# Attention over sorted edges: segment maxima on 72 (head, tile) rows, the one-hot on ScalarE, one table for sums and denominators

## The diff under test

- The scores are laid out as 72 rows, 9 per head: 8 tiles and one spare. Two masked reductions find the maxima of the first and last segment of each tile; two scans over one row of 72 join the tiles, and two scans over 72 rows of 128 edges do what those of 8 rows of 1,024 did. The masks are made in the first stage and loaded per batch.
- The one-hot comes from ScalarE: eight Abs of (iota - target) and one Relu of 1 minus that.
- Sums and denominators lie in one tensor, so that one addition and one rescale serve both.
- The probabilities for the product with v are read from PSUM; the forward scan stays in PSUM. The weights of q and k are reordered, so that the 16 terms of a head lie side by side.
- All engines have a new order: the one-hot is made a batch ahead, and the scores are used a batch later.

The core of the added lines (what they replace is in the kernel above):

```diff
+        self.masks = nc.dram_tensor("masks", [TILES + 1, 4 * P], BF, kind="Internal").ap()
+        self.row_pens = nc.dram_tensor("row_pens", [2, TILES], FP, kind="Internal").ap()
...
+            nc.vector.tensor_scalar(masks[:, :, 0, :], begins, -BIG, None, ALU.mult).then_inc(pens_ready, 1)
...
+            nc.vector.tensor_scalar(masks[:, :, 2, :], in_tiles(f[:, 0, :]), 1.0, BIG, ALU.subtract, ALU.mult).then_inc(pens_ready, 1)
...
+            by_dim = lambda ap: ap[:, 0:2 * D].rearrange("p (t d h) -> p t h d", t=2, h=HEADS)
+            by_head = lambda ap: ap[:, 0:2 * D].rearrange("p (t h d) -> p t h d", t=2, h=HEADS)
+            for t in range(2):
...
+                if on(3):
+                    c, par = s - 3, (m - 3) % 2
+                    wait(sp, backward_done, c - 1)
+                    tiles = bass.ds(8 * c, 8)
+                    sp.dma_start(masks[:, par, :, :],
+                                 mem.masks[bass.ds(8 * c, 9), :].unsqueeze(0).to_broadcast([HEADS, 9, 4 * P])).then_inc(masks_loaded[par], 16)
+                    for n in range(2):
+                        sp.dma_start(per_head(row_pens[:, par, n, :])[:, :, 1:9],
+                                     mem.row_pens[n:n + 1, tiles].unsqueeze(1).to_broadcast([1, HEADS, 8])).then_inc(masks_loaded[par], 16)
...
+                    dve.sem_inc(max_steps, 1)
+                    for n in range(2):
+                        nc.vector.tensor_tensor_reduce(masked[:, n, :], ps_score, masks[:, par, 2 + n, :], 1.0, -BIG,
+                                                       ALU.add, ALU.max, tops[:, n:n + 1]).then_inc(tops_ready, 1)
...
+                        nc.vector.tensor_reduce(by_tile(score[:, m2 % 2, :])[:, 4 * g:4 * g + 4, :],
+                                                prod[:, g, :].rearrange("e (k h d) -> e k h d", k=4, h=HEADS),
+                                                AX.X, ALU.add).then_inc(score_ready, 1)
...
+                    dve.wait_ge(rows_ps, c + 1)
+                    nc.vector.tensor_tensor_scan(before[:, par, :], row_pens[:, par, 0, :], ps_tails[:, 0:row], -FAR,
+                                                 ALU.add, ALU.max).then_inc(rows_ready, 1)
+                    nc.vector.tensor_tensor_scan(after[:, 0:row][:, ::-1], row_pens[:, par, 1, ::-1], ps_heads[:, 0:row][:, ::-1], -FAR,
+                                                 ALU.add, ALU.max).then_inc(rows_ready, 1)
...
+                    dve.wait_ge(columns_ps, c + 1)
+                    nc.vector.tensor_tensor_scan(ps_forward, masks[:, par, 0, :], ps_score, ps_before,
+                                                 ALU.add, ALU.max).then_inc(forward_done, 1)
+                    dve.wait_ge(forward_done, c + 1)
+                    wait(dve, ref_ps, c)
+                    nc.vector.tensor_tensor_scan(refs[:, ::-1], masks[:, par, 1, ::-1], ps_forward[:, ::-1], ps_after,
+                                                 ALU.add, ALU.max).then_inc(backward_done, 1)
+                if on(3):
+                    dve.wait_ge(ref_ps, c + 1)
+                    wait(dve, p_ready, 2 * c)
+                    nc.vector.tensor_tensor(below[:, :].rearrange("e (k h) -> e k h", h=HEADS), by_tile(score[:, par, :]), by_tile(ps_ref),
+                                            ALU.subtract).then_inc(below_ready, 1)
                 if on(4):
...
+                    node = mem.sums[:, :, bass.ds(first, 1)]
+                    dve.wait_ge(alpha_ready, 2 * (b + 1))
+                    wait(dve, added, 8 * b)
+                    nc.vector.tensor_tensor(node, node, alpha[:, m % 2, :].unsqueeze(2), ALU.mult).then_inc(rescaled, 1)
...
+                        window = mem.sums[:, :, bass.ds(first, P)]
+                        nc.vector.tensor_tensor(window, window, pair_win, ALU.add).then_inc(added, 8)
...
+                        p = ps_p[:, 4 * g:4 * g + 4, :].unsqueeze(2).to_broadcast([P, 4, DH, HEADS])
+                        nc.vector.tensor_tensor(pv[:, par, 4 * g:4 * g + 4, 0:D].rearrange("e k (d h) -> e k d h", h=HEADS),
                                                 kv[:, slot:slot + 4, D:2 * D].rearrange("e k (d h) -> e k d h", h=HEADS), p,
                                                 ALU.mult).then_inc(pv_ready, 1)
...
+                    nc.tensor.transpose(ps_score, score[:, par, :], mem.ident[:, :]).then_inc(score_ps, 1)
...
+                    nc.tensor.transpose(ps_tails[:, 1:1 + row], tops[:, 1:2], mem.ident[0:row, 0:row])
+                    nc.tensor.matmul(per_head(ps_tails[:, 0:row])[:, :, 0], mem.ones[0:1, 0:1], per_head(before[:, 1 - par, :])[:, :, 8],
+                                     start=True, stop=True).then_inc(rows_ps, 1)
+                if on(1):
...
                     targets_to_edges(0)
+                if on(3):
+                    pe.wait_ge(rows_ready, 2 * (c + 1))
+                    pe.sem_inc(column_steps, 1)
+                    nc.tensor.transpose(ps_before, before[:, par, :], mem.ident[0:1, 0:1])
+                    nc.tensor.transpose(ps_after, after[:, 2:2 + row], mem.ident[0:1, 0:1]).then_inc(columns_ps, 1)
...
+                    wait(pe, pv_ready, 2 * c)
+                    pe.sem_inc(column_steps, 1)
+                    nc.tensor.matmul(ps_gap, per_head(after[:, 0:row])[:, :, 1], mem.ones[0:1, 0:1], start=True, stop=False)
+                    nc.tensor.matmul(ps_gap, per_head(before[:, par, :])[:, :, 0], minus_one[0:1, 0:1],
+                                     start=False, stop=True).then_inc(gap_ps, 1)
...
+                if on(1):
                     targets_to_edges(1)
+                if on(3):
+                    pe.wait_ge(gap_ready, c + 1)
+                    nc.tensor.matmul(ps_wide_gap, mem.expand[:, :], gap[:, :], start=True, stop=True).then_inc(wide_gap_ps, 1)
+                    pe.wait_ge(backward_done, c + 1)
+                    pe.wait_ge(alpha_ready, 2 * (c + 1))
+                    nc.tensor.transpose(ps_ref, refs[:, :], mem.ident[0:row, 0:row]).then_inc(ref_ps, 1)
...
+                if on(1):
...
+                    act.wait_ge(total_ps, b + 1)
+                    wait(act, windows_ready, 8 * b)
+                    nc.scalar.copy(total[:, :], ps_total[:, 0:wide]).then_inc(total_copied, 1)
...
+                    act.wait_ge(gap_ps, c + 1)
+                    wait(act, alpha_ready, 2 * c)
+                    nc.scalar.activation(gap[:, :], ps_gap, ACT.Relu).then_inc(gap_ready, 1)
+                    act.wait_ge(gap_ready, c + 1)
+                    wait(act, rescaled, c - 1)
+                    nc.scalar.activation(alpha[0:HEADS, par, 1:2], gap[:, :], ACT.Exp, scale=-1.0).then_inc(alpha_ready, 1)
+                    act.wait_ge(wide_gap_ps, c + 1)
+                    nc.scalar.activation(alpha[:, par, 0:1], ps_wide_gap, ACT.Exp, scale=-1.0).then_inc(alpha_ready, 1)
...
+                    wait(act, windows_ready, 8 * (c - 1))
+                    heads = below[:, :].rearrange("e (k h) -> e k h", h=HEADS)
+                    nc.scalar.activation(ps_p, heads, ACT.Exp).then_inc(p_ready, 1)
+                    nc.scalar.activation(pv[:, par, :, D:D + HEADS], heads, ACT.Exp).then_inc(p_ready, 1)
...
+                    nc.scalar.mul(targets[:, :], mem.rel[:, bass.ds(8 * s, 8)], -1.0).then_inc(targets_ready, 1)
+                    act.wait_ge(targets_ready, s + 1)
+                    wait(act, onehot_ready, s)
+                    for k in range(8):
+                        last = nc.scalar.activation(away[:, k, :], mem.iota[:, :], ACT.Abs, bias=targets[:, k:k + 1])
+                    last.then_inc(away_ready, 1)
+                    act.wait_ge(away_ready, s + 1)
+                    wait(act, windows_ready, 8 * (s - 3))
+                    nc.scalar.activation(onehot[:, 8 * m:8 * m + 8, :], away[:, :, :], ACT.Relu,
+                                         bias=1.0, scale=-1.0).then_inc(onehot_ready, 1)
```

More of the change, by code:

```diff
@@ L148, in load_bases, with load_first_tight @@
     return values
+def load_first_tight(nc, mem, engine_type, b):
+    _, values = nc.values_load_multi_w_load_instructions(
+        mem.first_tight[0:1, bass.ds(2 * b, 2)], engines=[engine_type], min_val=0, max_val=N,
+        skip_runtime_bounds_check_because="dst lies in 0..N-1, the padding edges have N, and the flag is 0 or 1")
+    return values
 def prepare(nc, mem, dst_tiles, next_tiles, dst_flat, prev_flat, next_flat, first_dst, batch_last):
@@ L155, in prepare @@
         tmp = sb_in(nc, ctx, "prep_i", [P, 5, TILES], I32)
-        f = sb_in(nc, ctx, "prep_f", [P, 4, TILES])
-        pen = sb_in(nc, ctx, "prep_pen", [P, 3, TILES], BF)
+        f = mem.sums[:, 0, 0:4 * TILES].rearrange("p (i t) -> p i t", i=4)
+        pen = sb_in(nc, ctx, "prep_pen", [P, TILES], BF)
+        masks = sb_in(nc, ctx, "prep_masks", [P, TILES // P, 4, P], BF)
+        single = sb_in(nc, ctx, "prep_single", [P, 3, TILES // P])
+        row_pens = sb_in(nc, ctx, "prep_row_pens", [P, 2, TILES // P])
```

(174 more changed lines are left out.)

185 lines of the change are left out of this document (81 added, 104 removed).

## What the kernel has to compute

```python
h = X @ W_in + b_in
q = (h @ Wq + bq).reshape(N, DH, NH) * DH ** (-0.5)
k = (h @ Wk + bk).reshape(N, DH, NH)
v = (h @ Wv + bv).reshape(N, DH, NH)
score = jnp.einsum('edh,edh->eh', q[rows], k[cols])
m = jax.ops.segment_max(score, rows, num_segments=N)
p = jnp.exp(score - m[rows])
denom = jax.ops.segment_sum(p, rows, num_segments=N)
attn = p / denom[rows]
out = jax.ops.segment_sum(attn[:, None, :] * v[cols], rows, num_segments=N)
```

## The kernel as it stood

| | |
|---|---|
| median of 3 runs | 11606.06 us (11598.69 to 11607.79) |
| profiled execution | 11588.36 us, span 11586.6 us |
| gathers of k and v, first to last start | 151.0 to 2958.2 us |
| VectorE busy, 1300 to 1800 us | 430.85 of 500 us |
| GpSimd busy, same stretch | 389.05 us |
| TensorE busy, same stretch | 344.91 us, granted clock 0.83 |
| ScalarE busy, same stretch | 97.28 us |
| DMA engines' share, same stretch | 0.30 |

### One profiled run, no edit

The page is one execution under the profiler, slowest core; times in us unless marked ns, Lnnn a source line. Parts: engine busy times, 40 slices in busy tenths (PEclk is TensorE's granted clock), DMA queues, the critical chain, the costliest instruction groups (busy, mean ns, idle before and its releaser), DMA issues. The chain is left out here.

```text
span 11586.6 us, 153645 instructions
## 1 busy us (share of the span) xinstructions
PE 7495.8 (65%) x30901; PEld 5547.0 (48%) x30902; DVE 6454.7 (56%) x14114; ACT 2473.7 (21%) x6180; POOL 8471.1 (73%) x8330
## 2 busy tenths in 40 slices
PE   5666667666466666666666666566666666666665
PEld 3555556555344444445555555444444434444443
DVE  7888888888744444444555555433333333444444
ACT  0111111111233333334555555100000000000000
POOL 4777777777377777776777777677777767777776
PEclk8888888888655555556777777555555555555555
DMA  5333323333333333332333333222222222222222
GB/s 155 86 85 86 88 84 85 86 85 85 106 87 92 92 92 93 92 89 79 92 93 92 92 92 93 58 61 62 63 63 62 62 58 60 65 67 66 66 66 65
DMA packets 797149, 940.93 MB, mean 81 GB/s; under 512 B 341083, under 2 KB 579461, under 8 KB 796806
## 3 DMA queue, kind: packets, MB, share of 16 engines
q0 software_dynamic: 292864, 654.84, 21.4%
q1 hardware_dynamic: 437302, 250.89, 7.8%
q10 hardware_dynamic: 66640, 32.13, 1.0%
HBM read 845.16 MB, written 59.34 MB: 78 GB/s over the span
## 5 line engine op out<-in xcount | busy, mean ns | idle before, releaser
L364 POOL DMA_INDIRECT c_rows<-rows,idx x3328 | 3144.3, 945 | 1100.5 <-issue 959.0
L1103 PE MATMUL bank<-c_onehot,c_rows 128*128 128x128 f32 x6656 | 2610.5, 497 | 1482.9 <-DMA c_rows<-rows,idx 1333.9
L1065 DVE TENSOR_TENSOR acc<-acc,bank 128x128 f32 x4992 | 1441.1, 289 | 3521.0 <-PE bank L1103 3017.6
L1103 PEld LDWEIGHTS bank<-c_onehot,c_rows 128*128 128x128 f32 x6656 | 1663.7, 311 | 2436.7 <-DMA c_rows<-rows,idx 1879.5
L364 POOL DMA_INDIRECT kv<-kv_rows,idx x1664 | 2174.0, 1306 | 773.5 <-issue 490.8
L364 POOL DMA_INDIRECT w_rows<-rows,idx x1664 | 1570.4, 944 | 680.9 <-issue 505.9
L364 POOL DMA_INDIRECT m_rows<-rows,idx x1664 | 1570.5, 944 | 534.2 <-issue 489.1
L1103 PE MATMUL bank<-w_onehot,w_scaled 128*128 128x128 f32 x3328 | 1288.7, 499 | 788.9 <-ACT w_scaled L1079 746.5
L1103 PEld LDWEIGHTS bank<-w_onehot,w_scaled 128*128 128x128 f32 x3328 | 830.8, 311 | 1251.2 <-ACT w_scaled L1079 1199.4
L1079 ACT ACTIVATE w_scaled<-w_rows,w_weight 128x128 f32<-128x128 f32 x1664 | 666.3, 401 | 1377.3 <-DMA w_rows<-rows,idx 974.9
L1178 DVE TENSOR_TENSOR_SCAN minT<-m_resets,minT,bank 128x512 f32<-128x512 bf16 x415 | 531.0, 1280 | 453.8 <-PE bank L1195 443.1
(11 more groups left out here) (177 smaller groups left out, 8101.2 us busy)
## 6 DMA issues: line engine op xcount, KB each, us to landing
w_a<-in_attr SPq DMA_DIRECT2D x208, 256.0 KB
m_resets<-start_pos SPq DMA_DIRECT2D x208, 256.0 KB
c_rows<-rows,idx POOLq DMA_INDIRECT x3328, 2.5
kv<-kv_rows,idx POOLq DMA_INDIRECT x1664, 3.0
w_rows<-rows,idx POOLq DMA_INDIRECT x1664, 2.5
m_rows<-rows,idx POOLq DMA_INDIRECT x1664, 2.5
idx<-in_src_tiles SPq DMA_DIRECT2D x1040, 4.0 KB
q_win<-q_rows SPq DMA_DIRECT2D x208, 64.0 KB
```

Of the source, the lines that this page charges most:

```text
L364: pool.indirect_dma_start(ring[:, slot, :], None, table, bass.IndirectOffsetOnAxis(ap=mem.idx[:, slot:slot + 1], axis=0)).then_inc(mem.gat ...
L1065: nc.vector.tensor_tensor(window, window, mem.bank[bank][:, k % 4 * P:(k % 4 + 1) * P], ALU.add).then_inc(added, 1)
L1103: nc.tensor.matmul(mem.bank[bank][:, k % 4 * P:(k % 4 + 1) * P], source, onehot[:, m % 2, k, :], start=True, stop=True).then_inc(sums_read ...
```

## Measured

The kernel now needs 6.0% less time.

The kernel takes 10915.65 us (median of 4 runs, 10899.08 to 10916.91) against 11606.92 us in the runs beside it: a ratio of 0.9401, 95% interval 0.9389 to 0.9413, 691 us less. The forecast was 11020 us, 10870 to 11250.

The account below looks back on a forecast made before the run. The prediction took GpSimd's stretched gathers to bound attention: 10.7 us per batch after the change, 208 x 2.9 = 600 us less, about 15 us more for masks, giving 11020 us, range 10870 to 11250.

Parts of the forecast that it names:

- Gathers pace the batch, and their stretching is what the change removes: Attention: gathers take 0.95 us alone, 2.18 us beside a VectorE scan; removing the stretch would save 3.6 us per batch.
- Eight gathers in 10.0 us are the floor: Attention, GpSimd: unstretched gathers at 0.95 + 0.30 us, eight in 10.0 us, the least time per batch.
- the ring of waits: Attention: path from exponentials through one-hot, its transposes, the scans and back, estimated at 9 to 11 us per batch.
- a forecast of 10.7 us: Attention: expected time per batch after the change, 2.9 us less in each of 208 batches.
- a ring of 14.5 us, with TensorE at a lower clock: Attention, the strongest contrary case: waits cost 14.5 us per batch, kernel 11800 us; chance of slower 0.03.
- VectorE at 7 us per batch: Attention: VectorE's work falls from about 11.7 to 7 us per batch, with shorter scans and the one-hot gone.
- ScalarE at 7 us: Attention: eight Abs and a Relu add 4.2 us, making ScalarE about 7 us busy per batch.
- The one-hot on ScalarE: Attention: the one-hot's 1.22 us leaves VectorE; ScalarE gains eight Abs of 0.388 us and a Relu of 1.06 us.
- About 15 us more for masks in the first stage: First stage: making the masks was expected to add about 15 us to the kernel.
- the same theory: Attention: stretched gathers paced the batch; with scans and one-hot reading one PSUM operand, 350 us less, about 11260 us.

## Afterwards

### Why the prediction was right, and for a wrong reason

**The main cause.** VectorE's program paced each batch of attention, and the change makes it shorter. Before, VectorE was busy 86% of the time, 11.65 of 13.57 us per batch. The trace before shows what it waited for in 1000 to 2500 us (us in total, times, longest):

```profile
DVE prod L467 <- issue: 111.8, 110, 3.6
DVE total L497 <- PE bank L624: 56.7, 66, 1.5
```

These are the loading of its program and a product of TensorE; no wait for a gather is among them. 4.6 us of its work were two scans along 1,024 edges that use 8 of 128 partitions; on 72 rows of 128 edges they take 0.49 and 0.48 us. With the old scans merely cut to 128 columns, in the old order and with the old one-hot, the kernel took 11075 us against 11600 us: 525 of the 691 us. That cut also shortens the gathers beside the scans, from 1316 to 1011 ns, but gathers without the stretch, at the old length of the scans, were worth nothing (11610 us against 11594 us).

**The rest.** VectorE idled 3.4 to 3.6 us at the head of each pass of its loop, every fourth batch, while its program was loaded. Without the instructions of a branch that no batch takes, the long gaps and 253 packets of the instruction queue were gone, and the old kernel took 75 us less; with the short scans as well it took 10982 us, 93 us less than with short scans alone. The new loop has no such gap. The last 66 us were not isolated. In that run GpSimd waited for VectorE only 9.5 us in 1000, with gathers of 1016 ns where the new kernel has 945 ns, so gathers held up are the likely cause: at 1016 ns eight of them alone need 10.5 us. But VectorE also waited 1.8 us per batch there for TensorE's transposes of the maxima, which the new order puts ahead of the product with q, and neither was tried by itself.

**Gathers pace the batch, and their stretching is what the change removes.** This is the step that failed. The stretch was real: 1.31 us in the mean against 0.945 us alone, 2.18 us beside a scan. With scans and one-hot reading one operand from PSUM, at unchanged length, the mean gather was back at 0.945 us, and the kernel took 11610 us against 11594 us. GpSimd's wait for VectorE rose from 81 to 433 us in 1500 us. The small wait had looked like an engine at its limit; it was an engine whose work had grown into its slack. The long gathers were the second limit, 8 x (1.31 + 0.30) = 12.9 us: with the loop's gap taken from VectorE, GpSimd's wait for it was down to 0.5 us per batch.

The Trainium skill has this lock in "SBUF — State Buffer", section "SBUF: two separate sides": a VectorE operation with two SBUF inputs and a GpSimd operation that reads SBUF exclude each other for the whole instruction. The trace agrees for the scans, where a gather, which reads its indices from SBUF, ended 0.76 us after the scan did. It also shows that the lock cost the kernel nothing while VectorE itself was behind.

**Eight gathers in 10.0 us are the floor, and the ring of waits lies close to it.** The number held, 10.24 us against a forecast of 10.7 us, and the ring was the limit: with six gathers per batch instead of eight the kernel took 10903 us, and GpSimd waited 3.0 us per batch. In the ring TensorE is busy 8.3 us per batch and waits 1.2 us for VectorE's scans over the row of 72.

**The case against the forecast: a ring of 14.5 us, with TensorE at a lower clock.** The danger was real in kind and small in size. The mean granted clock is 0.83 before and after, but in the new kernel the product with q runs mostly at 0.50 and takes 3.5 us per batch, where the old kernel had one of 2.0 us at 1.00. From these two an estimate: at 1.00 the ring would be about 1.4 us shorter, of which the gathers' 10.0 us would let 0.2 us through. This was not tried.

**VectorE at 7 us per batch, ScalarE at 7 us.** 6.4 us and 5.9 us. The sum over a head's 16 terms, for which the forecast names no saving, fell from 1069 to 678 ns. The new scans were put at 0.35 us and took 0.49 us.

**The one-hot on ScalarE.** The forecast took its 1.22 us off VectorE. With it back on VectorE, the positions 0 to 127 that it compares with (iota) in PSUM, the new kernel took 10899 us: no change, since VectorE waits 2.3 us per batch for TensorE anyway.

**About 15 us more for masks in the first stage.** The first gather starts 10.5 us later, at 161.5 us and not 151.0 us.

So the number was right, and partly by luck. The forecast takes a new batch time from the measured old one, and what had paced the old kernel does not enter that sum. The new batch rests on the floor of the gathers and on a ring put at 9 to 11 us without a working; both held, at 10.0 and 10.2 us, because the change lowers VectorE's work and the gathers together. Where the stretch alone was taken away, the same theory expected 350 us less, and nothing was gained.

### What to carry to other kernels

An engine that waits little is not for that the one that sets the pace: look whether any engine waits for it, and if its operations can stretch, take the stretch away and see whether the time falls or the wait grows. An in-order engine that is 86% busy and idles the rest at fixed places of its program is the first suspect. The scans here were paid by their length and not by their rows (128 elements took 0.47 us on 8 rows and 0.49 us on 72), so spread a scan over more partitions where the joining of the pieces costs less.

### What the runs showed of the hardware

- VectorE's loop over four batches was loaded anew in each pass, 3.4 to 3.6 us and about five packets. Fewer instructions in a branch that was never taken ended it: 59 packets in place of 312.
- A scan of 1,024 elements on 8 partitions took 2.33 us, from PSUM (2.336 us) as from SBUF; one of 128 elements took 0.47 us on 8 partitions and 0.49 us on 72.
- A gather that began beside an operation that reads two SBUF tensors ended 0.76 us (a scan) and 0.81 us (a product) after it: 2.18 us beside a 2.28 us scan, where one alone takes 0.945 us. Beside operations of 0.68 and 1.22 us in the new order the mean rose only from 945 to 975 ns.
- The same sum of 512 products into 32 took 1069 ns with its terms 8 elements apart, and 678 ns with its terms side by side.
- TensorE's granted clock fell within each batch: the 16 matmuls of the product with q took 2.0 us in a batch of the old kernel at 1.00, and take 3.5 us per batch in the new one, mostly at 0.50.
